# A fused tower kernel: where the key products, key transposes and first expert products stand in TensorE's program

## The diff under test

In group 1's projections the four key and value products (`joint`) run one after the other, and the hop and gate products follow in the next step. The first chunk step of group 1 (the key transposes in PE, the copies of their results in ACT) is issued after the first expert step of group 0, where it stood after the third. In the stretch before the experts' mask is there, PE makes the `w1hi` parts of the first three hidden products in banks 4, 5 and 3, between the useless products; `hidden` then adds the `w1lo` parts. From n = 4 on, the hidden products of group 0 are issued in twos, each two at the even step, and `back` stays at the odd steps. In ACT the Arctan of group 1 stands after two of the eight multiplications by `gcr`, where it stood after all of them. The counts of useless products change with that.

```diff
@@ -81,7 +81,7 @@
 
 
 ORDER = ("T0 T0 T0 T0 T1 T1 T0 T0 T1 T0 T1 P0 P0 T1 P0 T1 Q0 P0 T1 W0 P0 Q0 P1 Q0 P1 Q0 C0 Q0 Q0 P1 Q0 Q0 P1 C0 "
-         "C0 P1 C0 P1 C0 Q1 C0 Q1 C0 Q1 C0 C0 X0 X0 Q1 X0 C1 Q1 Q1 X0 Q1 X0 X0 X0 X0 Q1 X0 C1 C1 X0 C1 X0 C1 "
+         "C0 P1 C0 P1 C0 Q1 C0 Q1 C0 Q1 C0 C0 X0 C1 X0 Q1 X0 Q1 Q1 X0 Q1 X0 X0 X0 X0 Q1 X0 C1 C1 X0 C1 X0 C1 "
          "X0 C1 X0 C1 X0 C1 X0 C1 X0 X1 X0 X0 X1 X0 X0 X1 X0 X0 X1 X0 X0 X1 X1 X1 X1 X1 X0 X1 X1 X1 X1 X1 X1 "
          "X1 X1 X1 X1 X1 X1 X1 X1 X1 X1").split()
 
@@ -266,6 +266,7 @@
             hid_mm hid_set y_base b2_hi b2_lo y_mm y_copied yt_mm y_set""".split()
         S = {n: sem(n) for n in names}
         hid_bank = (0, 1, 3)
+        first_bank = (4, 5, 3)
         ksk_bank = (2, 6)
         x_bank = (0, 4)
         turn_bank = (6, 4)
@@ -297,6 +298,9 @@
 
         def pair(t, c):
             return t[:, c, :, :].rearrange("p f d -> p (f d)")
+
+        def hid_rows(at):
+            return bank[first_bank[at] if at < 3 else hid_bank[at % 3]][:, :]
 
         def flat(t):
             return t.rearrange("p a b -> p (a b)")
@@ -505,11 +509,14 @@
                 if g:
                     act.wait_ge(S["k_feat"], 2 * g + 1)
                     act.wait_ge(S["gcr_set"], 2)
-                    for t in range(8):
+                    for t in range(2):
+                        nc.scalar.mul(feat[:, g, 0, t, D:P], feat[:, g, 0, t, D:P], gcr[:, g, t:t + 1])
+                act.wait_ge(S["at_arg"], g + 1)
+                nc.scalar.activation(wscr[:, 3], wscr[:, 2], ACT.Arctan).then_inc(S["at_set"], 1)
+                if g:
+                    for t in range(2, 8):
                         ins = nc.scalar.mul(feat[:, g, 0, t, D:P], feat[:, g, 0, t, D:P], gcr[:, g, t:t + 1])
                     ins.then_inc(S["stored_q"], 1)
-                act.wait_ge(S["at_arg"], g + 1)
-                nc.scalar.activation(wscr[:, 3], wscr[:, 2], ACT.Arctan).then_inc(S["at_set"], 1)
                 yield
                 for k in range(2):
                     act.wait_ge(S["th_sum"], 2 * g + k + 1)
@@ -605,7 +612,7 @@
                         act.wait_ge(S["hid_mm"], at + 1)
                         if at >= HB:
                             act.wait_ge(S["y_mm"], (at - HB) // 2 + 1)
-                        nc.scalar.activation(hid[:, at % HB], bank[hid_bank[at % 3]][:, :], ACT.Gelu).then_inc(S["hid_set"], 1)
+                        nc.scalar.activation(hid[:, at % HB], hid_rows(at), ACT.Gelu).then_inc(S["hid_set"], 1)
                     if n == 18 and g == 0:
                         copy_y(1)
                     yield
@@ -719,7 +726,7 @@
                 pe.wait_ge(late_in, 16)
                 if g:
                     pe.wait_ge(S["center_set"], 1)
-                    spin_products(10, 2)
+                    spin_products(14, 2)
                 pe.wait_ge(S["x_set"], g + 1)
                 if g:
                     spin_products(2, 2)
@@ -764,9 +771,9 @@
                 joint(0, 3)
                 joint(1, 0)
                 if g:
+                    last_joints()
+                    yield
                     hop_and_gate()
-                    last_joints()
-                    yield
                     pe.wait_ge(S["h1_norm"], NG)
                     storage()
                     pe.wait_ge(S["h_mean_set"], NG)
@@ -780,7 +787,7 @@
                     pe.wait_ge(S["cos_set"], 1)
                     spin_products(3, 7)
                     pe.wait_ge(S["cos_set"], 2)
-                    spin_products(4, 7)
+                    spin_products(7, 7)
                 yield
                 pe.wait_ge(S["hop_set"], g + 1)
                 for c in range(NC):
@@ -865,6 +872,8 @@
                     at = g * NC + c
                     pe.wait_ge(S["qtr_set"], 2 * g + c // 2 + 1)
                     pe.wait_ge(S["ktr_set"], 2 * g + 2)
+                    if g:
+                        pe.wait_ge(S["hid_set"], 2)
                     if c:
                         pe.wait_ge(S["s_masked"], 2 * at - 1)
                     lo, hi = slice(0, D), slice(D, P)
@@ -975,16 +984,25 @@
                         mm = nc.tensor.transpose(bank[i + n][:, t * P:(t + 1) * P], f32[:, 4 * n + t, 0:2 * D], ident)
                     mm.then_inc(S["xp1_mm"], 1)
                 yield
-                if g == 0:
-                    spin_products(3, 2)
+                def first_product(n):
+                    nc.tensor.matmul(hid_rows(n), w1hi[:, n * HID:(n + 1) * HID], xp1[0][:, 0:512], start=True, stop=False)
+
+                if g == 0:
+                    pe.wait_ge(S["w1_hi"], 2)
+                    pe.wait_ge(S["ktr_set"], 4)
                     pe.wait_ge(S["at_arg"], 2)
                     spin_products(6, 2)
+                    pe.wait_ge(S["xp1_set"], 1)
+                    first_product(0)
+                    first_product(1)
                     pe.wait_ge(S["phi_set"], 2)
                     spin_products(5, 2)
                     pe.wait_ge(S["th_sum"], 4)
                     spin_products(6, 2)
                     pe.wait_ge(S["th_set"], 4)
                     spin_products(6, 2)
+                    pe.wait_ge(S["score_read"], 1)
+                    first_product(2)
                     pe.wait_ge(S["first_best"], 1)
                     spin_products(7, 2)
                 yield
@@ -1005,13 +1023,14 @@
                     k, e = n // E, n % E
                     if n == 0:
                         pe.wait_ge(S["xp2_set"], 2 * g + 1)
-                    if n == E or (n == 1 and g == 0):
+                    if n == E or (n == 4 and g == 0):
                         pe.wait_ge(S["xp2_set"], 2 * g + 2)
                     if n >= 3 or g:
                         pe.wait_ge(S["hid_set"], 16 * g + n - 2)
-                    o = bank[hid_bank[(16 * g + n) % 3]][:, :]
+                    o = hid_rows(16 * g + n)
                     toks = slice(k * 512, (k + 1) * 512)
-                    nc.tensor.matmul(o, w1hi[:, e * HID:(e + 1) * HID], xp1[g][:, toks], start=True, stop=False)
+                    if g or n >= 3:
+                        nc.tensor.matmul(o, w1hi[:, e * HID:(e + 1) * HID], xp1[g][:, toks], start=True, stop=False)
                     nc.tensor.matmul(o, w1lo[:, e * HID:(e + 1) * HID], xp2[g][:, toks], start=False,
                                      stop=True).then_inc(S["hid_mm"], 1)
 
@@ -1054,8 +1073,11 @@
                 else:
                     backs = {n: (n - 3,) for n in range(3, 19, 2)}
                 for n in range(19):
-                    if n < 16:
+                    if n < 16 and (g or n < 4):
                         hidden(n)
+                    elif n < 16 and n % 2 == 0:
+                        hidden(n)
+                        hidden(n + 1)
                     for first in backs.get(n, ()):
                         back(first)
                     if g and n == 12:
```

More of the change, by code:

```diff
@@ L766, in project @@
                 if g:
-                    hop_and_gate()
                     last_joints()
                     yield
+                    hop_and_gate()
                     pe.wait_ge(S["h1_norm"], NG)
```

## The program it belongs to

```python
def tower(x, mask, dist):                      # x [4, 512], dist [4, 512, 512]
    h = tok(x, mask, dist)                     # [4, 512, 64]
    h = h + attn(layernorm(h))
    return h + ffn(layernorm(h))

def attn(x):                                   # the parts the change touches
    ao = (gelu([x, pp] @ hop_w1 + hop_b1) @ hop_w2 + hop_b2)   # centers and widths of the windows
    content, values, key_ph = x @ mc_w + mc_b, x @ ve_w + ve_b, tanh(x @ cpe_w + cpe_b) * PI
    gate = sigmoid(gelu(x @ sg_w1 + sg_b1) @ sg_w2 + sg_b2)
    retrieved = cumsum(pos_phase * content) . query_phase      # causal, done in chunks of 128 tokens
    kv_ret = cumsum(store_phase * gate * values) . key_phase / sqrt(cumsum(gate) * 32)
    return x + layernorm(mh_out + kv_ret) @ out_w + out_b

def ffn(x):
    mask = one_hot(top_k(x @ Wg + bg, 2)).sum(-2)              # 2 of 8 experts per token
    h = gelu(einsum('td,edh->teh', x, W1) + b1)                # hidden 128
    return einsum('ted,te->td', einsum('teh,ehd->ted', h, W2) + b2, mask)
```

## The kernel as it stood

| | us |
|---|---|
| median of 2 runs | 164.42 (163.66 to 165.18) |
| the profiled execution's own time | 163.37 |
| its span | 161.7 |
| PE busy (TensorE products) | 149.7 (93%) |
| DVE busy (VectorE) | 113.5 (70%) |
| ACT busy (ScalarE) | 83.5 (52%) |
| the useless products of `spin_products` (L624) among PE | 31.4, 126 of them |
| granted TensorE clock, mean | 0.997 |

### One profiled run, no edit

How to read it: one execution, slowest core, us unless ns; L and a number is a source line. 1 busy time by engine, 2 the same in 40 slices (tenths; PEclk the granted TensorE clock), 3 DMA queues, 4 the chain that set the end, 5 groups by cost and what they waited for, 6 DMA issues and landing times.

```text
span 161.7 us, 2380 instructions
## 1 busy us (share of the span) xinstructions
PE 149.7 (93%) x816; PEld 85.0 (53%) x816; DVE 113.5 (70%) x339; ACT 83.5 (52%) x149; POOL 8.8 (5%) x38
## 2 busy tenths in 40 slices
PE   5899999979997999989999779999999999899991
PEld 1383365337693435467876436475576454553621
DVE  6999969978689888997598896893352888050202
ACT  3001152368468926973549368975215465744621
POOL 5311300050000000000000000000000000000000
PEclk9999999999999999999999999999999999999998
DMA  4999970300000000000000000000000000002011
GB/s 107 302 424 429 419 305 6 130 0 0 0 0 0 6 0 0 0 2 0 4 0 0 0 4 0 0 0 2 4 0 0 0 4 0 0 14 50 3 31 32
DMA packets 3779, 9.21 MB, mean 57 GB/s; under 512 B 2356, under 2 KB 2484, under 8 KB 3256
## 3 DMA queue, kind: packets, MB, share of 16 engines
q1 hardware_dynamic: 3768, 9.08, 15.3%
HBM read 8.55 MB, written 0.52 MB: 56 GB/s over the span
## 4 chain that ended last, share of the span: by engine, by line
PE 57%; DVE 33%; issue 5%; ACT 3%; POOL 0%; DVEq 0%; POOLq 0%
PE bank L1030 10%; PE bank L1014 6%; PE bank L624 5%; PE bank L1015 5%; PE bank L680 3%; DVE dist_sb L1155 2%; PE bank L658 2%; DVE invpos L1105 2%; PE bank L871 2%; DVE rs_v L1101 2%; PE bank L737 1%; DVE dist_sb L1314 1%; PE bank L637 1%; PE bank L975 1%; PE bank L801 1%
## 5 line engine op out<-in xcount | busy, mean ns | idle before, releaser
L624 PE MATMUL bank<-spin 128*128 128x512 bf16 x126 | 31.4, 394 | 2.9 <-POOL spin L340 2.0
L608 ACT ACTIVATE hid<-bank 128x512 f32<-128x512 f32 x32 | 17.8, 602 | 19.4 <-PE bank L1015 19.3
L624 PEld LDWEIGHTS bank<-spin 128*128 128x128 bf16 x126 | 12.0, 100 | 18.4 <-issue 4.1
L1030 PE MATMUL bank<-hid,ffn_sb 128*64 128x512 f32 x64 | 16.4, 612 | 0.0
L1014 PE MATMUL bank<-xp,w1hi 128*128 128x512 f32 x32 | 14.6, 457 | 0.4 <-ACT xp L588 0.4
L1507 DVE TENSOR_TENSOR h<-bank,h 128x256 f32<-128x256 f32 (+1 forms) x5 | 1.8, 366 | 18.2 <-PE bank L1041 12.3
L1015 PE MATMUL bank<-xp,w1lo 128*128 128x512 f32 x32 | 12.7, 396 | 0.0
L1401 DVE TENSOR_TENSOR dist_sb<-bank,fold_sb 128x256 f32<-128x256 f32 x16 | 6.0, 419 | 7.9 <-PE bank L876 7.3
L1014 PEld LDWEIGHTS bank<-xp,w1hi 128*128 128x128 f32 x32 | 6.0, 188 | 7.5 <-ACT hid L608 3.8
L1155 DVE TENSOR_TENSOR dist_sb<-dist_sb,mask_in 128x1024 f32<-128x1024 f32 x8 | 9.2, 1215 | 0.0
L680 PE MATMUL bank<-dist_sb,neigh 128*64 128x512 f32 x32 | 9.2, 698 | 0.0
(11 more groups left out here) (275 smaller groups left out, 307.8 us busy)
## 6 DMA issues: line engine op xcount, KB each, us to landing
dist_sb<-in_dist SPq DMA_DIRECT2D x4, 1024.0 KB, 11.3
mask_in<-in_mask SPq DMA_DIRECT2D x2, 512.0 KB, 8.4
fold_sb<-in_folded SPq DMA_DIRECT2D x1, 998.0 KB, 11.1
ffn_sb<-in_ffn SPq DMA_DIRECT2D x1, 816.0 KB, 17.7
late_sb<-in_late SPq DMA_DIRECT2D x1, 728.5 KB, 16.3
mask_in<-in_mrows SPq DMA_DIRECT2D x1, 512.0 KB, 3.2
out<-h SPq DMA_DIRECT2D x8, 64.0 KB, 1.7
early_sb<-in_early SPq DMA_DIRECT2D x1, 167.0 KB, 2.3
```

Of the source, the lines that this page charges most:

```text
L608: nc.scalar.activation(hid[:, at % HB], bank[hid_bank[at % 3]][:, :], ACT.Gelu).then_inc(S["hid_set"], 1)
L624: nc.tensor.matmul(bank[i][:, :], spin[:, 0:P], spin[:, :], start=True, stop=True)
L1030: mm = nc.tensor.matmul(bank[2][j * D:(j + 1) * D, :], K["e_w2"][:, (e + j) * D:(e + j + 1) * D], hid[:, (at + j) % HB], start=False, stop ...
```

## Expected

VectorE was taken to set the end from 94 to 107 us and TensorE behind the first Gelu; 0.85 + 0.3 + 0.7, or 1.9 us, off the median of 164.42 us gave 162.5 us, range 161.0 to 163.9 us.

## On the chip

The kernel now needs 1.0% more time.

| | before | after |
|---|---|---|
| median, us | 163.66 (13 runs, 162.09 to 166.11) | 164.84 (14 runs, 164.44 to 166.69) |
| the profiled execution's own time, us | 163.37 | 164.84 |
| its span, us | 161.7 | 163.1 |
| PE busy, us | 149.7 | 151.3 |
| DVE busy, us | 113.5 | 113.8 |

The changed kernel is slower by 1.0%: ratio 1.0102, with a 95% interval of 1.0069 to 1.0136. The times of the kernel before fall into two groups, near 163.5 us and, for five of the 13, at 165.18 to 166.11 us, and every ratio here is formed with the first group alone, so a ratio near 1 can stand beside a median that is 2 us lower.

The account below looks back on a forecast made before the run.

Parts of the forecast that it names:

- the run of key products: Group 1's four key and value products in one run: forecast off the path or saving under 0.1 us.
- VectorE sets the end there: At group 1's key and value products VectorE was taken as the bound, so their new order saves under 0.1 us.
- Key transposes ahead and the Arctan ahead: Before group 0's expert mask: transposes and copies some 6 us earlier, 0.85 us off the path; Arctan under 0.1 us.
- VectorE sets the end between 94 and 107 us and the useless products only fill: Before group 0's expert mask: VectorE's phase sums and mask bound the stretch; mask 0.9 us earlier, TensorE following by 0.85 us.
- First products ahead: At the experts' first Gelu: with `w1hi` parts made ahead it waits for one product less, 0.3 us.
- Hidden products in twos: Behind the first Gelu, where TensorE sets the end: fewer `w1hi` and `back` starts at 0.43 us, 0.7 us in all.
- The way to a slower kernel: Two hidden products in one gap, none in the next: late chunk masks, three or four 0.7 us waits, ending at 165.2 us.
- The three terms: Mask stretch 0.85 us, first Gelu of the experts 0.3 us, hidden products in twos 0.7 us; sum 1.9 us.

## Afterwards

### Why the prediction was wrong

The forecast was 162.5 us, 1.9 us under the kernel before, and the measured time is 164.84 us, 1.0% over it and outside the range of 161.0 to 163.9 us. The forecast started from 164.42 us, the middle of two executions at 163.66 and 165.18 us; from the median of thirteen, 163.66 us, the same terms give 161.8 us, so the start isn't what made it miss.

**The step that failed** is the sentence that the run of key products (the four key and value products of group 1 one after the other, hop and gate products behind them) lies off the path or saves under 0.1 us, because VectorE sets the end there. It counted the moved products as time on an engine with slack, and left out what they do to TensorE's clock. The term put at nothing measured 3.84 us. Each key and value product has a part with one row of weights (1 x 128, 0.80 us for its two instructions) ahead of its full part, and the third waited 0.26 us for ScalarE's copies. With the hop and gate products moved out from among them, the granted clock fell to 0.50, that is to 1.2 GHz of 2.4, at 57 us and came back at 64 us. In the stretches of 55 to 60 and 60 to 65 us it was 0.70 and 0.62, where the kernel before has 1.00. From the transposes of x at the start of group 1's projections to the products that take the Gelu of the hop (the hidden layer of the network that gives the windows' centers and widths), 22.38 us passed in place of 18.54.

**The main cause of the measured time** is this fall. With hop and gate put back between the products, and every other part of the change kept, the clock stayed at 1.00 and the kernel took 161.19 us in place of 164.84. With the order as changed and six useless full-width products put into the run, the clock stayed at 1.00 too and the time was 163.07 us, so it is the run without full-width work in it that costs the clock, not the new order of hop and gate. The four extra useless products ahead of the projections aren't the cause: they stood in the kernel of 161.19 us too, and with 10 instead of 14 the fall stayed, at 165.85 us. No long idle time went before the fall: PE is shown as busy for 4.74 of 5.00 us in the stretch where the clock falls, while the kernel before stood idle for 0.93 us at 50.6 us and in its profile kept 1.00. By the Trainium skill, page "TensorE: Matmul & The Clock Gate", section "What's actually happening", the throttled clock is the default and activity releases it. These profiles agree as far as they go: the same order with more work in the run kept 1.00. What the one-row products and what the 0.26 us of waiting have in the fall, no run here took apart.

The kernel before isn't free of this itself. In a later set ten of its 19 executions took 165.14 us or more, at a mean granted clock of 0.954 to 0.990, and with 14 in place of 10 useless products ahead of the projections, which fill its idle 0.93 us, none of ten was over 163.31 us. That it is the same fall, at the projections, is argued and not shown.

**VectorE sets the end there** was true of the kernel before, whose chain of waits stands on VectorE up to 73.39 us, and stopped being true: after, the chain stands on TensorE from 55.92 to 76.52 us. TensorE had 27 useless products to make up to the Gelu of the hop and was done 0.44 us ahead of it by its wait; the change made them 30, which with hop and gate put back fitted to 0.08 us. They stand in the program and are made whether or not TensorE is late, so the delay went straight through: the products on the Gelu began 3.00 us behind their input, which itself came only 0.89 us later than before (18.69 us behind the transposes of x, from 17.80 us). With seven of the useless ones left out the fall stayed and the kernel took 163.08 us, 1.76 us less.

**Key transposes ahead and the Arctan ahead**, forecast to let VectorE subtract, and so form group 0's expert mask, 0.9 us earlier and TensorE follow by 0.85 us, came out at that size. VectorE's idle time before its subtraction fell from 1.35 to 0.46 us. Counted from the products on the hop's Gelu, the transposes that wait for the mask came at 108.00 - 73.60 = 34.40 us in place of 105.86 - 70.57 = 35.29 us: 0.89 us, forecast 0.85. The Arctan ahead saved 0.08 us: VectorE's two instructions around it start 0.21 us apart (99.73 and 99.94 us), from 0.29 us (96.80 and 97.09 us). One part of the account was loose: that VectorE sets the end between 94 and 107 us and the useless products only fill. The mask is ready at 105.40 us before and 107.36 us after, 1.07 us earlier by the same count, and TensorE starts the transposes 0.46 and 0.64 us behind it, straight from its useless products with no idle time, and the chain of waits runs through these in both kernels. So TensorE was last here too, by a little; it gained because the key transposes left its own queue as well.

**First products ahead** (the `w1hi` parts of the first three hidden products made before the mask is there): the first Gelu of the experts came 1.12 us earlier by the same count (109.95 - 73.60 = 36.35, from 108.04 - 70.57 = 37.47 us), so 0.23 us come from these, forecast 0.3.

**Hidden products in twos** (from n = 4 on, two per step): from there to group 1's first hidden product (140.65 - 73.60 = 67.05, from 139.20 - 70.57 = 68.63 us) a further 0.46 us were gained, forecast 0.7. Of the starts at 0.43 us the second of each two was spared as forecast (0.24 us at 115.41 us), but TensorE got new waits, of 0.48 and 0.22 us, as its timeline of the kernel after shows (a third, of 0.22 us for a Gelu, stands at 110.60 us, ahead of the fourth hidden product):

```profile
130.44 0.50 PE L1045 MATMUL bank<-xp,eb 32*128 32x512 f32 x1 [0.48 <-ACT proj L605]
...
138.10 1.08 PE L1049 MATMUL bank<-hid,ffn_sb 128*64 128x512 f32 x4 [0.22 <-ACT hid L615]
```

The first is for ScalarE's copy of group 0's first outputs (L605, 129.82 to 130.39 us). TensorE's timeline of the kernel before has none of the three. No run took this part alone, so what of the 0.24 us missing is due to them isn't shown. The way to a slower kernel that the prediction named, late masks in the chunks at 0.7 us each, didn't come: no such wait is in the timeline after.

The three terms sum to 1.58 us measured against 1.85 forecast, and the whole tail behind the Gelu's products is 1.63 us shorter. Without the run of key products, the forecast gain of 1.9 us would have been near: that kernel's profiled span is 159.9 us, 1.8 us under that of the kernel before, and its ratio of 0.9897 is 1.7 us of 163. Some of that nearness is luck: 1.53 us of the 1.8 lie behind the Gelu's products, and four more useless products ahead of the projections, which the forecast gave no gain, brought the kernel before alone to a ratio of 0.9955 (0.9911 to 0.9999).

### What to carry to other kernels

Work moved on an engine with slack can still act through that engine's clock. Look at what is left in the stretch it leaves. Here a run of four products, each with a one-row part, and one wait of 0.26 us lost TensorE its clock though it never stood idle for long, and full-width work between them, real (161.19 us) or useless (163.07 us), kept it.

Useless products that hold the clock must be counted against the slack behind them. Where they fill it to the brim, a delay on TensorE goes to the end; taking the last seven out was worth 1.76 us here while the clock fell. In another place an idle 0.93 us was worth filling: four more useless products there took the kernel before from a median of 165.14 to 162.41 us.

### What the runs showed of the hardware that wasn't expected

The granted clock in the records isn't always the clock that was had. The first products behind TensorE's start, 4 x 512 in bf16, in the timelines of the kernel before and after, with a granted clock of 1.00 in both up to 9 us:

```profile
5.62 1.09 PE L637 MATMUL bank<-thn 4*100 4x512 bf16 x2 [0.48 <-DVE thn L1109]
```

```profile
5.62 0.68 PE L644 MATMUL bank<-thn 4*100 4x512 bf16 x2 [0.48 <-DVE thn L1131]
```

The two take 1.09 us in the kernel before and 0.68 us in the kernel after: by their length those before ran at a lower clock under a record of 1.00. In the kernel after a fall comes later, at about 9.2 us, and is in the record. By the Trainium skill, page "TensorE: Matmul & The Clock Gate", section "Seeing it yourself", the clock's trace events on trn2 have been observed to be unreliable; these rows agree. It also means that a mean clock of 0.957 against 0.997 overstates the difference between these two executions, one of whose falls is missing from the record.

Up to the transposes of x of group 1 the programs differ little or not at all, and the eight profiled executions get there at 50.88 to 52.55 us (52.03 before, 51.22 after): the three with the early fall in the record at 50.88 to 51.22 us, the other five at 51.71 to 52.55 us. Differences of spans under 1.5 us between single profiles are therefore read from a common event onwards, not from the start.
